# Transposing each gathered tile once, reading repeated rows from DRAM, and splitting the last dense layers into fp32r passes

**Profiler page.** One profiled execution on the slowest core, in us unless ns is written; L12 is line 12 of the kernel. 1 busy time (PEld: TensorE's weight loads), 2 busy tenths in 40 slices (PEclk: granted clock), 3 DMA queues, 4 the chain that ended last, 5 costly groups with the idle time before them and its releaser, 6 DMA issues.

```text
span 2591.0 us, 32288 instructions
## 1 busy us (share of the span) xinstructions
PE 2445.0 (94%) x8140; PEld 1505.2 (58%) x8140; DVE 2257.7 (87%) x2481; ACT 1760.4 (68%) x2410; POOL 1972.5 (76%) x1206
## 2 busy tenths in 40 slices
PE   1699999999999999999999999999999999999999
PEld 0355565656656565666666565666656556666643
DVE  1679999999989999999999998999999899999961
ACT  1567777767767776777777676767767676777731
POOL 6778788787878878787887878788887778855630
PEclk9799999999999999999999999999999999999999
DMA  2544453444445344444544453444445344444400
GB/s 66 136 115 123 113 140 107 126 118 129 110 112 139 107 129 115 129 110 124 128 116 123 113 139 102 125 123 122 117 117 135 102 126 122 121 119 119 117 35 0
DMA packets 194463, 296.02 MB, mean 114 GB/s; under 512 B 41251, under 2 KB 55843, under 8 KB 194286
## 3 DMA queue, kind: packets, MB, share of 16 engines
q1 hardware_dynamic: 174454, 290.48, 40.4%
q0 software_dynamic: 19968, 5.15, 2.2%
q10 hardware_dynamic: 8, 0.01, 0.0%
HBM read 285.65 MB, written 9.84 MB: 114 GB/s over the span
## 4 chain that ended last, share of the span: by engine, by line
POOL 57%; issue 21%; DVE 7%; PE 7%; ACT 6%; DMA 1%; POOLq 0%; SPq 0%; ACTq 0%; DVEq 0%
POOL p_lo L458 36%; POOL emb L447 21%; DVE prod L774 4%; PE acc L924 4%; ACT p_hi L564 3%; ACT hid L534 2%; PE acc L981 1%; DVE d_lo L785 1%; DVE stage L780 1%; PE hid L972 1%; PE hid L970 1%; DVE prod L754 1%; PE hid L971 1%; DVE part L792 0%; ACT direct L547 0%
## 5 line engine op out<-in xcount | busy, mean ns | idle before, releaser
L458 POOL TENSOR_TENSOR p_lo<-prod,p_hi 128x1024 fp32r<-128x1024 f32 x576 | 1372.9, 2391 | 365.8 <-ACT p_hi L564 360.9
L774 DVE TENSOR_TENSOR prod<-hid,x_copy 128x1024 f32<-128x1024 f32 x1024 | 1225.8, 1212 | 112.3 <-POOL p_lo L458 95.5
L924 PE MATMUL acc<-prod,w_sb 128*128 128x512 f32 (+1 forms) x2688 | 1229.7, 593 | 1.2 <-ACT direct L547 1.1
L564 ACT ACTIVATE p_hi<-prod 128x1024 fp32r<-128x1024 f32 x576 | 608.1, 1056 | 253.9 <-DVE prod L774 243.6
L924 PEld LDWEIGHTS acc<-prod,w_sb 128*128 128x128 f32 (+1 forms) x2688 | 504.3, 190 | 465.3 <-issue 426.7
L534 ACT ACTIVATE hid<-acc,b_sb 32x512 f32<-32x512 f32 x1024 | 659.7, 644 | 130.8 <-DVE prod L774 110.0
L447 POOL DMA_INDIRECT emb<-tbl_in,ids_tile x624 | 598.9, 960 | 157.1 <-issue 125.8
L924 PE MATMUL acc<-p_hi,w_hi 128*128 128x512 f32 x1152 | 555.8, 482 | 19.5 <-ACT direct L547 11.2
L572 ACT ACTIVATE d_hi<-stage 128x512 fp32r<-128x512 f32 x512 | 306.0, 598 | 289.7 <-DVE stage L780 283.1
L924 PE MATMUL acc<-p_hi,w_lo 128*128 128x512 f32 x1152 | 452.4, 393 | 0.0
L924 PE MATMUL acc<-p_lo,w_hi 128*128 128x512 f32 x1152 | 366.2, 399 | 62.6 <-POOL p_lo L458 62.2
(11 more groups left out here) (41 smaller groups left out, 666.2 us busy)
## 6 DMA issues: line engine op xcount, KB each, us to landing
x_copy<-x_scratch SPq DMA_DIRECT2D x1280, 128.0 KB, 2.9
x_shift<-x_scratch SPq DMA_DIRECT2D x441, 234.0 KB
emb<-tbl_in,ids_tile POOLq DMA_INDIRECT x624
x_scratch<-x_t SPq DMA_DIRECT2D x64, 78.0 KB
x_scratch<-x_t SPq DMA_DIRECT2D x64, 40.0 KB
z_scratch<-z SPq DMA_DIRECT2D x32, 64.0 KB
x_copy<-w_split_in SPq DMA_DIRECT2D x1, 1664.0 KB
x_copy<-z_scratch SPq DMA_DIRECT2D x2, 768.0 KB, 5.3
```

Of the source, the lines that this page charges most:

```text
L458: nc.gpsimd.tensor_tensor(p_lo[:, at, :, :], prod[:, pos, :, :], p_hi[:, at, :, :].bitcast(F32), ALU.subtract).then_inc(lo_ready, 1)
L564: nc.scalar.activation(p_hi[:, index % P_RING, :, :], prod[:, pos, :, :], ACT.Copy).then_inc(hi_ready, 1)
L774: nc.vector.tensor_tensor(prod[:, slot, :, :], left.unsqueeze(1).to_broadcast([P, PAIR, COLS]), x_copy[:, r % XC, pair * PAIR:(pair + 1) * ...
L924: return nc.tensor.matmul(bank, w, rhs, start=first, stop=last)
```

**Timings so far.**

- time before, median of 3 runs: 2592.85 us (2591.85 to 2593.41)
- profiled execution, its own time: 2593.17 us
- its span in the profile: 2591.0 us
- TensorE busy: 2445.0 us (94%)
- VectorE busy: 2257.7 us (87%)
- GpSimd busy: 1972.5 us (76%)
- ScalarE busy: 1760.4 us (68%)
- DMA: 296.02 MB, mean 114 GB/s
- chain that ended last: POOL 57%, issue 21%, DVE 7%, PE 7%, ACT 6%

**Reference program.**

```python
def cin(x, W0, W1, W2, b0, b1, b2):        # x: (2048, 39, 16)
    h = x
    for i, S in enumerate([128, 128, 128]):
        Wr = Ws[i].reshape(39, h.shape[1], S)
        out = relu(einsum('bfd,bgd,fgs->bsd', x, h, Wr) + bs[i][None, :, None])
        if i != 2: h, direct = out[:, :64], out[:, 64:]
        else:      direct = out
        outs.append(direct)
    return sum(concatenate(outs, axis=1), axis=-1)     # (2048, 256)
e = stack([tbl_f[ids[:, f]] for f in range(39)], axis=1)
z = cin(e, ...)
h = maximum(concatenate([z, dense_ctx], axis=1) @ W_top1 + b_top1, 0)   # 272 -> 512
h = maximum(h @ W_top2 + b_top2, 0)                                     # 512 -> 256
y = h @ W_top3
```

**Patch.**

1. TensorE transposes each gathered tile once, in five transposes of up to 128 columns (`turn_tile`), straight from the gathered buffer. ScalarE takes the result to SBUF in two evictions a tile, and four DMAs file the whole tile in DRAM.
2. Layer 0's repeated factor, which was `x_rep` in PSUM, is now an eighth row set of `x_shift`, loaded from DRAM with a zero stride. Only block 0 still transposes a threefold copy.
3. The staged tiles of kind D, before in a PSUM bank, sit in two SBUF buffers.
4. GpSimd starts the gathers of a tile when the tile before has been transposed, not when ScalarE has copied it.
5. The first two dense layers run in three fp32r passes (the 16 dense inputs, with both halves stacked on 96 rows, in one); weights and inputs are rounded by ScalarE and their remainders formed by VectorE.

```diff
-        x_scratch = nc.dram_tensor("x_scratch", (SCR, XROWS, COLS), F32)
+        x_scratch = nc.dram_tensor("x_scratch", (SCR, XROWS * DIM, P), F32)
...
-        x_rep = ps("x_rep", [ROWS0, COLS])
+        turned = ps("turned", [P, 2, COLS])
...
-        stage = ps("stage", [P, COLS])
+        x_rep = acc[0:ROWS0, 1, :]
...
+            def write_x(t, r):
+                rows = x_scratch.ap()[r // BPT % SCR, :, :]
+                def file(first, turn, turns, n):
+                    first, n_all = first * DIM, turns * n
+                    sp.dma_start(rows[first:first + n_all, :].rearrange("(c p) b -> p c b", c=turns),
+                                 x_t[0:n, turn * P:(turn + turns) * P].rearrange("p (c b) -> p c b", c=turns)
+                                 ).then_inc(scratch_written, 16)
+                whole = (XROWS - FIELDS) // TURN
+                sp.wait_ge(x_t_ready, t * 2 + 1)
+                file(0, 0, TURNS - 1, P)
+                file(FIELDS, 0, whole, P)
+                file(FIELDS + whole * TURN, whole, 1, (XROWS - FIELDS - whole * TURN) * DIM)
+                sp.wait_ge(x_t_ready, t * 2 + 2)
+                file((TURNS - 1) * TURN, TURNS - 1, 1, LAST_ROWS)
+                sp.wait_ge(scratch_written, t * (16 * FILES) + 16 * FILES)
...
-                for k in range(K0):
+                for k in range(K0 + 1):
-                    src = bass.AP(tensor=x_scratch, offset=(slot * XROWS + k * DELTAS) * COLS,
-                                  ap=[[COLS, FIELDS], [COLS, DELTAS], [1, COLS]])
-                    sp.dma_start(x_shift[0:ROWS0, k, :], src).then_inc(shift_loaded, 16)
+                    src = bass.AP(tensor=x_scratch, offset=row_of(r, k * DELTAS if k < K0 else 0),
+                                  ap=[[DIM * P, FIELDS], [DIM * P if k < K0 else 0, DELTAS], [1, COLS]])
+                    sp.dma_start(x_shift[0:ROWS0, k, :].bitcast(F32), src).then_inc(shift_loaded, 16)
...
+                if r % BPT == 2 and r < BLOCKS - BPT:
+                    write_x(t + 1, r + BPT)
                 if r < BLOCKS - 2:
-                    write_x(n + 2, r + 2)
                     load_shift(n + 2, r + 2)
...
                 if not (isinstance(t, int) and t == 0):
-                    pool.wait_ge(emb_copied, t)
+                    pool.wait_ge(transposed, t * 2)
+                if isinstance(t, int) and t == 1:
+                    pool.wait_ge(emb_repeated, 1)
+                    pool.wait_ge(emb_wrapped, 2 * DELTAS)
                 pool.sem_inc(gathers_begun, 1)
...
-            def copy_emb(t):
-                act.wait_ge(gathered, (t + 1) * (16 * FIELDS))
...
-                nc.scalar.activation(dst, src, ACT.Copy).then_inc(emb_copied, 1)
-            def read_x(m, r):
...
-                nc.scalar.activation(x_t[:, :], x_rep[:, :], ACT.Copy).then_inc(x_t_ready, 1)
+            def read_x(t):
+                act.wait_ge(transposed, t * 2 + 1)
+                act.wait_ge(scratch_written, t * (16 * FILES))
+                nc.scalar.activation(x_t[:, 0:COLS], turned[:, 0, :], ACT.Copy).then_inc(x_t_ready, 1)
+                act.wait_ge(transposed, t * 2 + 2)
+                nc.scalar.activation(x_t[0:LAST_ROWS, COLS:COLS + P], turned[0:LAST_ROWS, 1, 0:P],
+                                     ACT.Copy).then_inc(x_t_ready, 1)
...
+            def round_inputs(c):
+                act.wait_ge(z_loaded if c < CHUNKS - 1 else last_z_loaded, 32)
+                nc.scalar.activation(p_hi[:, c, :, :], z_all[:, :, c, :], ACT.Copy).then_inc(z_hi_ready, 1)
+                if c >= 2:
+                    act.wait_ge(mlp1_done, M1 * (c - 1))
+                nc.scalar.activation(dense_parts[:, c % 2, :], dense_raw[:, c * COLS:(c + 1) * COLS],
+                                     ACT.Copy).then_inc(dense_hi_ready, 1)
             def read_h1(c):
-                for i in range(0, M1, 2):
+                for i in range(M1):
+                    bank = hid[i // NG][:, i % NG, :]
                     act.wait_ge(mlp1_done, M1 * c + i + 1)
+                    if c >= 1:
+                        act.wait_ge(h1_lo_ready, M1 * (c - 1) + i + 1)
+                    nc.scalar.activation(h1_raw[:, i, :], bank, ACT.Relu,
+                                         bias=bt1_sb[:, i:i + 1]).then_inc(h1_raw_ready, 1)
                     if c >= 2:
                         act.wait_ge(mlp2_done, M2 * (c - 1))
+                    nc.scalar.activation(h1_hi[c % 2][:, i, :], bank, ACT.Relu,
+                                         bias=bt1_sb[:, i:i + 1]).then_inc(h1_hi_ready, 1)
...
-                    x_rep[:, :].unsqueeze(1).to_broadcast([ROWS0, n, COLS]),
+                    repeated.unsqueeze(1).to_broadcast([ROWS0, n, COLS]),
...
-                        if index >= 1:
-                            dve.wait_ge(tile_lo, count)
-                        nc.vector.tensor_tensor(stage[:, :], left, x_copy[:, r % XC, pair * PAIR + tile[0], :],
+                        if index >= STAGES:
+                            dve.wait_ge(tile_lo, count + (1 - STAGES))
+                        nc.vector.tensor_tensor(stage[:, index % STAGES, :], left,
+                                                x_copy[:, r % XC, pair * PAIR + tile[0], :],
...
+            def part_h1(c):
+                for i in range(M1):
+                    dve.wait_ge(h1_hi_ready, M1 * c + i + 1)
+                    nc.vector.tensor_tensor(h1_lo[c % 2][:, i, :], h1_raw[:, i, :],
+                                            h1_hi[c % 2][:, i, :].bitcast(F32),
+                                            ALU.subtract).then_inc(h1_lo_ready, 1)
...
+            def turn_tile(t):
+                pe.wait_ge(gathered, (t + 1) * (16 * FIELDS))
+                if not (isinstance(t, int) and t == 0):
+                    pe.wait_ge(x_t_ready, t * 2)
+                for c in range(TURNS):
+                    n = P if c < TURNS - 1 else LAST_ROWS
+                    last = nc.tensor.transpose(turned[0:n, c // DB, c % DB * P:(c % DB + 1) * P],
+                                               emb_turn[:, c * P:c * P + n], ident[:, :])
+                    if c >= TURNS - 2:
+                        last.then_inc(transposed, 1)
...
             def mlp1(c):
...
-                    nc.tensor.matmul(bank, wt1_z[:, 0, cols], z_all[:, 0, c, :], start=True, stop=False)
-                    nc.tensor.matmul(bank, wt1_z[:, 1, cols], z_all[:, 1, c, :], start=False, stop=False)
-                    nc.tensor.matmul(bank, wt1_d[:, cols], dense_sb[:, c * COLS:(c + 1) * COLS],
+                    for k in range(2):
+                        cols = slice(k * H1 + i * P, k * H1 + (i + 1) * P)
+                        nc.tensor.matmul(bank, wt1_hi[:, cols], p_hi[:, c, k, :], start=(k == 0), stop=False)
+                        nc.tensor.matmul(bank, wt1_lo[:, cols], p_hi[:, c, k, :], start=False, stop=False)
+                        nc.tensor.matmul(bank, wt1_hi[:, cols], p_lo[:, c, k, :], start=False, stop=False)
+                    nc.tensor.matmul(bank, wd_parts[:, i * P:(i + 1) * P], dense_parts[:, c % 2, :],
                                      start=False, stop=True).then_inc(mlp1_done, 1)
...
             def mlp2(c):
...
-                        last = nc.tensor.matmul(acc[:, i, :], wt2_sb[:, k, i * P:(i + 1) * P], h1[:, c % 2, k, :],
-                                                start=(k == 0), stop=(k == M1 - 1))
+                        nc.tensor.matmul(acc[:, i, :], wt2_hi[:, cols], h1_hi[c % 2][:, k, :],
+                                         start=(k == 0), stop=False)
+                        nc.tensor.matmul(acc[:, i, :], wt2_lo[:, cols], h1_hi[c % 2][:, k, :],
+                                         start=False, stop=False)
+                        last = nc.tensor.matmul(acc[:, i, :], wt2_hi[:, cols], h1_lo[c % 2][:, k, :],
+                                                start=False, stop=(k == M1 - 1))
...
-                if r < BLOCKS - 2:
-                    transpose_block(n + 2, r + 2, t if r % BPT < 2 else t + 1)
+                if r % BPT == 2 and r < BLOCKS - BPT:
+                    turn_tile(t + 1)
```

More of the change, by code:

```diff
@@ L67 @@
 EARLY_GATHERS = (18, 6, 15)
-SCR = 4
+SCR = 2
 XC = 2
+TURN = P // DIM
+TURNS = -(-FIELDS // TURN)
+LAST_ROWS = (FIELDS - (TURNS - 1) * TURN) * DIM
+FILES = 4
+STAGES = 2
 READ0_AFTER, READ1_AFTER = (7, 9, 9), (7, 9, 9)
@@ L83 @@
 EARLY_SUM01_AFTER = 3
-EARLY_EMB_AFTER = 7
 WRAP = FIELDS + (K0 - 1) * DELTAS
 assert all(KINDS[1][i] != "D" for i in (*READ0_AFTER, READ2_AFTER, READ_X_AFTER, SUM01_AFTER))
-assert all(KINDS[2][i] != "D" for i in (*READ1_AFTER, READ2_AFTER, EMB_AFTER, *FIRST_AFTER))
+assert all(KINDS[2][i] != "D" for i in (*READ1_AFTER, READ2_AFTER, *FIRST_AFTER))
 DENSE = 16
+D_ROWS = 96
+MLP_LOADS = 3 + 2 + 2 * 3
 H1, H2 = 512, 256
@@ L91 @@
 CHUNKS = BATCH // COLS
-assert SLOTS[1] == SLOTS[2] == NG * SG and KF % PAIR == 0 and BPT == 4 and SCR == BPT
```

(108 more changed lines are left out.)

131 lines of the change are left out of this document (65 added, 66 removed).

**After the run.** Change in run time: +17.2%.

The changed kernel takes 3038.7 us (median of 4 runs, 3036.29 to 3040.22) against 2593.13 us (2591.85 to 2593.55) in the same comparison: ratio 1.1718, 95% interval 1.1698 to 1.1739. It is 445.6 us slower, where 35 us faster was forecast.

What follows compares the result with a forecast made beforehand. TensorE was taken to pace the main loop, GpSimd close behind, and to bound the last dense layers. From 2592.85 us, 11 (transposes), 4 (start) and 20 (dense layers) came off: 2558 us, range 2538 to 2576.

Steps and rivals of the forecast that it cites:

- VectorE keeps its work: Main loop: VectorE's work was to stay the same, reading the repeated row from SBUF instead of PSUM; no time change counted.
- The dense layers: Last dense layers, bound by TensorE: fp32r passes were to save 27 us, of which 20 us stays.
- switches, waits and first roundings: Dense layers: format switches, waits for rounded halves and first roundings were to give back about 7 us of 27.
- The start: Kernel start: GpSimd, idle 7.88 us until the gather buffer was freed, gathers earlier; some 4 us reaches the end.
- The transposes: Main loop on TensorE: fewer transposes save 1.2 us a tile, 18 us over 15 tiles, 11 us counted.
- GpSimd's hold on the loop: Main loop: TensorE waited only 45.0 us for GpSimd's remainders in 1,900 us, about 0.9 us a block.
- The rival named: Main loop: GpSimd's wait for a transposition and the eighth load add 1 us per block, about 2619 us; slower 0.04.

**Why the prediction was wrong.**

**The main cause.** The change was forecast to save 35 us and cost 445.6 us (3038.7 against 2593.13 us, ratio 1.1718). It moved one input of two kinds of VectorE instruction from PSUM to SBUF, so that both inputs lie in SBUF, and such an instruction waits while GpSimd reads SBUF for its own subtraction, 2.4 us at a time and 576 times. The staged tiles' subtraction went from 682 to 1588 ns in the mean (512 of them, 464 us), layer 0's products from 1079 to 1686 ns (252, 153 us). VectorE, which had 333 us of idle time in a span of 2591 us, became the engine that paces the loop: there it was busy 97.7% of the time instead of 93.2%, and a block takes 45.4 us instead of 37.63.

**What shows it.** In the trace of the changed kernel, the staged tiles' subtractions that overlap none of GpSimd's take 679 ns in the mean (121 of them), those that overlap one 1869 ns (391). In the kernel before, the staged tiles in SBUF alone gave 2901.71 us and the repeated rows from DRAM alone 2773.25 us, against 2592.46: 309 and 181 us. Putting the staged tiles back in PSUM in the changed kernel, with a tile's transposes split over two blocks to free the bank, gave 2757.81 us, 281 us back. Cutting GpSimd's subtraction to 8 columns, which leaves the low part of its products out of the result, brought both VectorE groups back to 682 and 1214 ns in the changed kernel, with their operands where they were, and the time to 2535.37 us. Keeping GpSimd as busy as ever (74% of the span, 72% in the changed kernel) but with memsets, which write and don't read, left them at 683 and 1222 ns and the time at 2602.01 us.

**The step that failed.** The prediction said that "VectorE keeps its work, since reading the repeated row from SBUF replaces reading PSUM". An instruction alone does keep its time (the fastest staged-tile subtraction takes 670 ns after the change), but not beside GpSimd's subtraction, which takes 1401 us of the 3036: the products that read the row went from 1079 to 1686 ns. For the move of the staged tiles, the larger half of the loss (309 us alone, against 181 for the row), there was no term at all. The page before offered a hint: none of VectorE's tensor-by-tensor groups in the loop had both inputs in SBUF, and GpSimd's subtraction, with both in SBUF, was the largest group of all (1372.9 us).

The Trainium skill, "SBUF — State Buffer", section "SBUF: two separate sides", states the rule: VectorE and GpSimd share one pair of SBUF ports, held whole for an instruction, and a VectorE instruction with two SBUF inputs contends there only against a GpSimd operation that reads SBUF. These runs agree on what waits and beside what: 1588 ns in the mean beside reads, 683 ns beside memsets. The ports themselves no run here shows.

**The terms that were right.** The dense layers: 20 us less were forecast, and from the first dense product to the end the time fell from 86.8 to 61.4 us, of which 2.5 us went into a longer gap ahead of them (3.31 against 0.82 us): 22.9 us. Behind that gap the first 13 products start every 0.43 us instead of 0.23 (granted clock 0.71 from 2975 to 2985 us), some 2.6 us of the 7 that the forecast allowed for switches, waits and first roundings. The start: 4 us were forecast, and the second tile's first gather began at 59.56 us instead of 63.60, GpSimd's first subtraction at 82.04 instead of 85.84. TensorE's first contraction began at 64.4 us in both, and whether the 4 us reached the end isn't shown.

**The transposes.** Fewer transposes were to save TensorE 18 us, and 11 of them were to reach the end. The work did vanish (80 transposes of 273 ns are left of 256), but no gain can be seen, because the last contraction of the loop ended 468.3 us later (2971.7 us against 2503.4). Without the collision the gain did not come either. With GpSimd's subtraction cut in both kernels, the changed one took 2535.37 us and the one before 2512.35, and VectorE waited 152 us for rows from DRAM (82.3 for the shifted rows, 70.1 for the copies) where it had waited 14.4. With memsets in place of the subtraction, the run nearest to the change without its collision, the changed kernel took 2602.01 us, where the kernel before took 2592.29 and 2558 was forecast. Which part of the new filing and loading makes the rows late stays open.

**GpSimd's hold on the loop was undersized.** The prediction went by the 45.0 us in 1900 us that TensorE was seen to wait for GpSimd. Cutting GpSimd's subtraction in the kernel before freed 80 us (2592.46 to 2512.35). The waits of one engine on another can miss what goes round through a third: in the 1900 us of the loop in which the 45.0 were read, VectorE waited 74.8 us for the same subtraction to free its buffers.

**The rival named.** GpSimd waiting for a transposition and the eighth load were to add 1 us a block at worst, 2619 us. The direction came true, the mechanism did not: in the changed kernel VectorE waited 13.3 us in all for the shifted rows (9.4 before), and GpSimd idled 158.1 us ahead of its gathers (157.1 before). Late rows weigh once the collision is gone, as above.

**What to carry to other kernels.**

Before a VectorE operand moves from PSUM to SBUF, look at the other input and at what GpSimd does meanwhile: if both inputs would lie in SBUF and GpSimd runs long instructions that read SBUF, count up to GpSimd's whole instruction for each of VectorE's that meets one (here 2.4 us, and 4.67 where two ran back to back), and set the sum against VectorE's idle time. When an engine's busy time grows with the same instructions, compare the mean of each group and then its minimum and maximum: a minimum that stayed and a maximum many times as long say that a wait is inside the record. To price such a wait, cut the other engine's instruction to a few columns, and to learn its kind, replace reads by writes of about the same total length.

**What the runs showed of the hardware.**

- VectorE's recorded duration includes the wait: up to 5431 ns for an instruction of 670 ns. It outlasted two GpSimd instructions run back to back (4.67 us), so it did not get in between them. In 22 such cases VectorE's record began up to 0.21 us ahead of GpSimd's (1119.14 against 1119.33 in the row shown), and 64 others that began up to 0.37 us ahead took 0.68 us. What decides is open.
- Between the two subtractions the wait falls mostly on VectorE: GpSimd's own went from 2391 to 2439 ns only.
- GpSimd's indirect gathers do not hold VectorE up (with GpSimd's subtraction cut, no staged-tile subtraction of VectorE took over 695 ns), but they grew: from 960 ns to 1260 ns in the changed kernel, 187 us in all, and to 1026 ns there with GpSimd's subtraction cut, against 959 ns in the kernel before with the same cut. The trace shows beside what. From 100 us on, the 157 gathers that overlap neither a staged-tile subtraction nor a layer 0 product take 965 ns at most in the changed kernel, the 408 that do take up to 1952 ns. In the kernel before, where those VectorE instructions had an input in PSUM, no gather from 100 us on takes over 971 ns.
- The two parts measured alone cost 309 and 181 us, 490 together; the whole change cost 468.3 us up to the last contraction of the loop, so the two add up nearly in full.
